# Attention: one score product per bank with the maximum in its contraction rows, the maxima turned and spread in two halves

### What is the reference?

```python
qkv = x @ W_attn.T + b_attn
q, k, v = jnp.split(qkv, 3, axis=2)
q, k, v = (to_heads(q), to_heads(k), to_heads(v))
q, k = _apply_rope(q, k, sin, cos)
scores = jnp.einsum('bhqd,bhkd->bhqk', q, k) / jnp.sqrt(jnp.float32(HS))
scores = jnp.where(causal, scores, -jnp.inf)
w = jax.nn.softmax(scores, axis=-1)
y = jnp.einsum('bhqk,bhkd->bhqd', w, v)
y = y.transpose(0, 2, 1, 3).reshape(Bx, Tx, Cx)
return y @ W_o.T + b_o
```

### Which lines change?

Each group of heads is now two pairs. The keys of a pair fill all 128 contraction rows: for each of the two heads, the high part twice, the low part, and 16 rows of ones. The queries beside them hold low part, high part and high part again, and in two of the rows that meet ones stand the high and low parts of the negated maximum. One product (two of half width for the last bank of a group) so gives a whole bank. The maxima reach those rows by way of a TensorE transpose, a ScalarE copy and four small transfers from SyncE, once for heads 0 to 7 and once for heads 8 to 15. The queries are spread by eight transfers instead of four. The order of work in a step changes on PE, ACT, DVE and SyncE: the first scores come ahead of the second query-key-value product, and the tail's products move to the end of the step, into another work bank.

```diff
-        st_ka = sb("at_st_ka", [P, NT, NH, 2, HS])
-        st_kb = sb("at_st_kb", [P, NT, NH, 2, HS])
+        st_k = sb("at_st_k", [P, NT, NH, 4, HS])
         qc = sb("at_qc", [P, NG, SEQ], F32R)
-        ka = [sb(f"at_ka{i}", [P, NG, SEQ], F32R) for i in range(2)]
-        kb = [sb(f"at_kb{i}", [P, NG, SEQ], F32R) for i in range(2)]
-        qm = [sb(f"at_qm{i}", [P, NG, 4, SEQ], F32R) for i in range(2)]
+        kp = [sb(f"at_kp{i}", [P, PAIRS, SEQ], F32R) for i in range(2)]
+        qp = [sb(f"at_qp{i}", [P, PAIRS, 2, SEQ], F32R) for i in range(2)]
         km = sb("at_km", [P, NG, 4, SEQ], F32R)
...
-        cb = sb("at_cb", [P, NT, 2, NH], BF16)
-        cz = sb("at_cz", [P, SEQ], BF16)
+        cb = sb("at_cb", [P, NT, 2, 2, PAIRS])
+        cz = [sb(f"at_cz{i}", [2 * PAIRS, SEQ], F32R) for i in range(2)]
...
-        ot = sb("at_ot", [P, NG, SEQ])
+        ot = [sb(f"at_ot{i}", [P, NG, SEQ]) for i in range(2)]
...
+        def maximum_rows(eng, par, g):
+
+            for e in range(2):
+                for c in range(2):
+                    eng.dma_start(qp[par][bass.ds(64 * e + MAX_ROW + c, 1), 4 * g:4 * g + 4, e, :].bitcast(F32),
+                                  cz[g][PAIRS * c + e:PAIRS * c + PAIRS:2].bitcast(F32)).then_inc(max_in[g], 16)
+
         def stage_low(eng, f, t):
 
             eng.wait_ge(st_hi, 4 * f + 2 * t + 2)
-            eng.tensor_tensor(st_q[:, t, :, 1, :].bitcast(F32R), m1[:, t, 0:NH, :], st_q[:, t, :, 0, :],
+            eng.tensor_tensor(st_q[:, t, :, 0, :].bitcast(F32R), m1[:, t, 0:NH, :], st_q[:, t, :, 1, :],
                               ALU.subtract).then_inc(st_lo[t], 1)
-            eng.tensor_tensor(st_kb[:, t, :, 0, :].bitcast(F32R), m1[:, t, NH:, :], st_ka[:, t, :, 0, :],
+            eng.tensor_tensor(st_k[:, t, :, 2, :].bitcast(F32R), m1[:, t, NH:, :], st_k[:, t, :, 0, :],
                               ALU.subtract).then_inc(st_lo[t], 1)
 
...
             def step(b, par, front, back, tail):
+                if back:
+                    for g in range(2):
+                        sp.wait_ge(cz_a, 2 * b + g + 1)
+                        maximum_rows(sp, par, g)
                 if not front:
                     return
                 f, new = b + 1, 1 - par
-                for copied, count, out, src, landed in ((hd_k, 4, km, ka[new], km_in), (hd_q, 2, qm[new], qc, qm_in)):
-                    sp.wait_ge(copied, count * f + count)
-                    if isinstance(b, int) and copied is hd_q:
-                        sp.wait_ge(masks, f + 2)
-                    for j in range(4):
-                        rows = slice(32 * j, 32 * j + 32)
-                        sp.dma_start(out[rows, :, j, :].bitcast(F32), src[rows].bitcast(F32)).then_inc(landed, 16)
+                keys = kp[new][:].rearrange("p (n i) s -> p n i s", i=2)
+                sp.wait_ge(hd_k, 4 * f + 4)
+                for j in range(4):
+                    sp.dma_start(km[bass.ds(32 * j, 32), :, j, :].bitcast(F32),
+                                 keys[bass.ds(64 * (j % 2), 32), :, j // 2].bitcast(F32)).then_inc(km_in, 16)
+                if isinstance(b, int):
+                    sp.wait_ge(masks, f + 2)
+                queries = qp[new][:].rearrange("p (n i) e s -> p n i e s", i=2)
+                sp.wait_ge(hd_q, 2 * f + 2)
+                for j in range(4):
+                    row, i, e = 64 * (j % 2), j // 2, j % 2
+                    sp.dma_start(queries[bass.ds(row, 2 * HS), :, i, e].bitcast(F32),
+                                 qc[bass.ds(32 * j, 2 * HS)].bitcast(F32)).then_inc(qm_in, 16)
+                    sp.dma_start(queries[bass.ds(row + 2 * HS, HS), :, i, e].bitcast(F32),
+                                 qc[bass.ds(32 * j + HS, HS)].bitcast(F32)).then_inc(qm_in, 16)
...
-            g.memset(st_kb[:, :, :, 1, :], 0.0).then_inc(prep, 1)
+            g.memset(st_k[:, :, :, 3, :], 1.0).then_inc(prep, 1)
...
-                def copy_group(s, n):
+                def copy_group(s, n, dst):
                     act.wait_ge(pv_ps, NG * s + n + 1)
-                    act.copy(ot[:, n, :], ps[:, PV_BANK, 0:SEQ]).then_inc(ot_a, 1)
+                    act.copy(dst[:, n, :], ps[:, PV_BANK, 0:SEQ]).then_inc(ot_a, 1)
...
-                    act.copy(st_ka[:, t].bitcast(F32R), k.unsqueeze(2).to_broadcast([P, NH, 2, HS])).then_inc(st_hi, 1)
+                    act.copy(st_q[:, t, :, 1, :].bitcast(F32R), q).then_inc(st_hi, 1)
+                    act.copy(st_k[:, t, :, 0:2, :].bitcast(F32R),
+                             k.unsqueeze(2).to_broadcast([P, NH, 2, HS])).then_inc(st_hi, 1)
...
                 def copy_k(t):
-                    for i, dst in ((1, ka[new]), (2, kb[new])):
-                        act.wait_ge(hd_ps, 6 * f + 3 * t + i + 1)
-                        act.copy(dst[:, :, t * P:(t + 1) * P],
-                                 ps[:, WORK + i].rearrange("p (g t) -> p g t", g=NG)).then_inc(hd_k, 1)
+                    for i in range(2):
+                        act.wait_ge(hd_ps, 6 * f + 3 * t + i + 2)
+                        act.copy(kp[new][:, 4 * i:4 * i + 4, t * P:(t + 1) * P],
+                                 ps[:, WORK + i].rearrange("p (g t) -> p g t", g=4)).then_inc(hd_k, 1)
+
+                def copy_maxima(g):
+                    act.wait_ge(cz_ps, 2 * b + g + 1)
+                    act.copy(cz[g][:], ps[0:2 * PAIRS, PV_BANK, 0:SEQ]).then_inc(cz_a, 1)
 
                 def exponentials(n):
                     for c in range(3):
@@ -725,29 +748,33 @@
                     bank_out(act.copy, ps, h_all, 4, h_a)
                     bank_out(act.copy, ps, h_all, 6, h_a)
                 if tail:
-                    copy_group(z, NG - 1)
-                if tail:
-                    act.wait_ge(yt_ps, z + 1)
-                    act.copy(flat(y_hi[:]), ps[:, WORK + 1, :]).then_inc(yhi_s, 1)
+                    copy_group(z, NG - 1, ot[new])
+                if back:
+                    copy_maxima(0)
                 if front:
                     stage(0)
                 if back:
-                    act.wait_ge(cz_ps, b + 1)
-                    act.copy(cz[0:32, :], ps[0:32, PV_BANK, 0:P].bitcast(BF16)).then_inc(cz_a, 1)
                     exponentials(0)
+                    copy_maxima(1)
                 if front:
                     copy_k(0)
+                if back:
+                    exponentials(1)
+                if front:
                     stage(1)
                 if back:
-                    exponentials(1)
-                    copy_group(b, 0)
+                    copy_group(b, 0, ot[par])
                 if front:
                     copy_k(1)
                 if back:
                     exponentials(2)
-                    copy_group(b, 1)
+                    copy_group(b, 1, ot[par])
+                if tail:
+                    act.wait_ge(yt_ps, z + 1)
+                    act.copy(flat(y_hi[:]), ps[:, WORK + 2, :]).then_inc(yhi_s, 1)
+                if back:
                     exponentials(3)
-                    copy_group(b, 2)
+                    copy_group(b, 2, ot[par])
 
...
+                def minus_maxima(g):
+
+                    top = cm[:, :, PAIRS * g:PAIRS * g + PAIRS]
+                    v.wait_ge(mx_v, UNITS * b + (UNITS // 2) * (g + 1))
+                    v.tensor_scalar(cb[:, :, g, 0, :].bitcast(F32R), top, -1.0, None, ALU.mult).then_inc(cb_v, 1)
+                    v.wait_ge(cb_v, 4 * b + 2 * g + 1)
+                    v.scalar_tensor_tensor(out=cb[:, :, g, 1, :].bitcast(F32R), in0=top, scalar=-1.0,
+                                           in1=cb[:, :, g, 0, :], op0=ALU.mult, op1=ALU.subtract).then_inc(cb_v, 1)
+
...
                     maxima(1)
+                    minus_maxima(0)
                 if front:
                     qkv_out(0)
-                if tail:
-                    for t in range(NT):
-                        v.wait_ge(ot_ps, NT * z + t + 1)
-                        acc = ps[:, WORK + t].rearrange("p (h d) -> p h d", h=NH)
-                        v.reciprocal(rc[:, t], acc[:, :, HS]).then_inc(rc_v, 1)
-                    for t in range(NT):
-                        acc = ps[:, WORK + t].rearrange("p (h d) -> p h d", h=NH)
-                        v.wait_ge(rc_v, NT * z + t + 1)
-                        v.tensor_tensor(yv[:, t].rearrange("p (h d) -> p h d", h=NH), acc[:, :, 0:HS],
-                                        rc[:, t].unsqueeze(2).to_broadcast([P, NH, HS]), ALU.mult).then_inc(y_v, 1)
                 if back:
...
-                if tail:
-                    v.wait_ge(yhi_s, z + 1)
-                    v.tensor_tensor(flat(y_lo[:]), ps[:, WORK + 1, :], flat(y_hi[:]).bitcast(F32),
-                                    ALU.subtract).then_inc(ylo_s, 1)
                 if back:
                     maxima(3)
-
-                    v.wait_ge(mx_v, UNITS * b + UNITS)
```

(177 more changed lines are left out.)

13 lines of the change are left out of this document (5 added, 8 removed).

### What did one profiled run look like?

The page is one execution under the profiler, slowest core; times in us unless marked ns, Lnnn a source line. Parts: engine busy times, 40 slices in busy tenths (PEclk is TensorE's granted clock), DMA queues, the critical chain, the costliest instruction groups (busy, mean ns, idle before and its releaser), DMA issues. The chain is left out here.

```text
span 650.9 us, 12294 instructions
## 1 busy us (share of the span) xinstructions
PE 487.6 (75%) x4016; PEld 373.0 (57%) x4031; DVE 448.5 (69%) x876; ACT 251.1 (39%) x472; POOL 268.3 (41%) x286
## 2 busy tenths in 40 slices
PE   0524575388999999999998286687839999999910
PEld 0423564255767676676755165465628888888800
DVE  7899958683958667595851377975627777777717
ACT  1312233126254462626435066166714434444400
POOL 0299965635425252543513213210024555555310
PEclk9856775689999999999999788778959999999975
DMA  5300002202020201202020231146532222222129
GB/s 126 100 1 1 0 0 78 56 9 65 1 67 1 65 21 43 64 0 64 0 65 1 72 136 60 32 130 246 153 119 65 81 73 81 73 81 72 50 81 330
DMA packets 29372, 44.99 MB, mean 69 GB/s; under 512 B 4833, under 2 KB 20961, under 8 KB 28833
## 3 DMA queue, kind: packets, MB, share of 16 engines
q1 hardware_dynamic: 22704, 26.03, 14.9%
q0 software_dynamic: 4464, 14.42, 6.5%
q10 hardware_dynamic: 2176, 4.19, 1.8%
HBM read 26.94 MB, written 9.31 MB: 56 GB/s over the span
## 5 line engine op out<-in xcount | busy, mean ns | idle before, releaser
L794 DVE TENSOR_REDUCE at_cm<-psum 128x2 f32<-128x512 f32 (+1 forms) x96 | 60.3, 681 | 48.6 <-remote 47.6
L683 POOL TENSOR_SCALAR_AFFINE_SELECT at_pt<-at_pt 128x512 f32<-128x512 f32 x64 | 42.8, 680 | 59.5 <-ACT at_pt L718 57.3
L718 ACT ACTIVATE at_pt<-psum 128x512 f32<-128x512 f32 x96 | 56.0, 601 | 18.6 <-PE psum L1005 16.0
L1748 POOL DMA_INDIRECT ex_xin<-x_scratch,fetch_i x39 | 37.8, 970 | 57.3 <-SPq L1659 38.0
L1799 PE MATMUL ex_ps<-w_all,ex_h_hi 128*128 x156 | 59.3, 414 | 0.4 <-issue 0.4
L1754 POOL DMA_INDIRECT y_scratch<-ex_y,place_i x39 | 38.4, 986 | 50.2 <-DVE ex_y L1877 50.2
L666 POOL TENSOR_TENSOR at_m<-at_qk,at_rope 128x256 f32<-128x256 f32 x32 | 33.3, 1063 | 54.4 <-DVE at_qk L802 54.4
L462 PE MATMUL psum<-s_a_re,s_zc 128*32 128x64 f32 x512 | 25.3, 297 | 40.2 <-DVE s_a_re L334 24.1
L1782 PE MATMUL ex_ps<-w_all,ex_x_hi 128*128 x156 | 50.6, 406 | 0.8 <-DVE ex_x_lo L1852 0.8
L1835 ACT CAST ex_h_hi<-ex_ps 128x512 fp32r<-128x512 f32 x39 | 22.9, 587 | 73.0 <-PE ex_ps L1789 73.0
L1862 DVE TENSOR_TENSOR ex_hb<-ex_ps,shared_place 128x512 f32<-128x512 f32 x39 | 27.0, 692 | 28.7 <-PE ex_ps L1789 16.0
(11 more groups left out here) (281 smaller groups left out, 1413.0 us busy)
## 6 DMA issues: line engine op xcount, KB each, us to landing
ro_wst<-in_rw SPq DMA_DIRECT2D x16, 512.0 KB, 3.7
at_km<-at_ka SPq DMA_DIRECT2D x32, 128.0 KB, 2.6
at_qm<-at_qc SPq DMA_DIRECT2D x32, 128.0 KB, 2.5
co_y<-y_scratch ACTq DMA_DIRECT2D x8, 512.0 KB, 7.4
x_scratch<-shared_place POOLq DMA_DIRECT2D x4, 512.0 KB, 3.0
shared_place<-in_b_all POOLq DMA_DIRECT2D x1, 2048.0 KB, 8.1
out<-h_all SPq DMA_DIRECT2D x8, 256.0 KB, 5.6
s_c_re<-in_x_t SPq DMA_DIRECT2D x2, 512.0 KB, 7.2
```

What stands on the lines that cost most here:

```text
L683: g.affine_select(out=d, in_=d, compare_op=ALU.is_ge, fill=0.0, base=0, pattern=[[0, 4], [1, P]], channel_multiplier=-1).then_inc(msk_g, 1)
L718: act.activation(pt[n % 2][:, c * 512:(c + 1) * 512], ps[:, SCORE + u % 4, :], ACT.Exp, scale=1.0 / math.sqrt(HS)).then_inc(ex_a, 1)
L794: v.tensor_reduce(dst, ps[:, SCORE + u % 4].rearrange("p (h k) -> p h k", h=4 if c == 0 else 2), AX_X, ALU.max).then_inc(mx_v, 1)
L1748: g.indirect_dma_start(out=xin[i % 2][:], out_offset=None, in_=x_dram, in_offset=bass.IndirectOffsetOnAxis(ap=fetch_i[:, i:i + 1], axis=0) ...
```

### What were the times without the change?

| | before |
|---|---|
| time, median of 3 runs | 648.07 us (647.8 to 650.69) |
| profiled execution | 652.64 us |
| span of its instructions | 650.9 us |
| mean granted TensorE clock | 0.883 |
| PE busy | 487.6 us (75%) |
| PE weight loads | 373.0 us (57%) |
| DVE (VectorE) busy | 448.5 us (69%) |
| ACT (ScalarE) busy | 251.1 us (39%) |
| POOL (GpSimd) busy | 268.3 us (41%) |

### What was predicted before the run?

TensorE was the bound, but its 5.4 us a step would be lost to a chain across engines of 27 to 29 us; steady steps gain about nothing, the ends 8 us: 648 - 8 = 640 us, range 624 to 656.

### What happened to the run time?

The edit cost 1.7% of the run time.

The changed kernel takes 659.59 us (median of 4 runs, 658.07 to 661.02) against 647.93 us before: a ratio of 1.017, 95% interval 1.0129 to 1.0211. It is slower by about 11.7 us, and lies outside the predicted range of 624 to 656 us. The profiled execution took 658.07 us and its span is 656.3 us.

A forecast was written before the change was run, and what follows sets the result against it.

The forecast's parts named there:

- nothing for the six steady steps: Steady steps: the engine-crossing chain was estimated at 27 to 29 us against 28.7 us, so a step gains about nothing.
- the two ends: Step without a tail about 3 us less, last back step about 5 us less; together 648 - 8 = 640 us.
- TensorE was the bound before, and loses work: Steady step: TensorE busy 27.89 of 28.7 us; twelve score banks at 0.45 us less each save 5.4 us.
- The saving is swallowed by a chain: Steady step: the new order makes a chain across engines, from VectorE's reductions to the next, of 27 to 29 us.
- Its first link: Start of the chain: twelve VectorE reductions with one query-key-value eviction between, about 11 us before the first group's last scores.
- the way to the other side: Gaps in TensorE's work lower its clock; with handoffs steady steps take 30.5 us, kernel 656 us; chance of slower 0.24.
- The transfers of the maxima are hidden: Steady step: the maximum transfers were to be hidden behind the reductions and the second query-key-value product; no size given.

### Why was the prediction wrong?

The prediction gave 640 us, faster by 8 us; the kernel takes 659.59 us, 1.7% slower than before. Its sum had two terms, nothing for the six steady steps and -8 us for the two ends, and both failed. The steps cost 12.2 us more: 7.8 us because the chain through a step is longer than the old step, and 4.4 us because the granted clock fell in some of them. The ends gained nothing. Together that is 20.2 us, about the 19.6 us between forecast and time.

**The main cause is the new order of work.** It ties three engines into a chain through each step that is 29.97 us long at full clock where the old step took 28.67 us. With the new operands and transfers but the old order the kernel took 637.98 us, 1.7% faster than before (0.9826, interval 0.9772 to 0.988), with steady steps of 27.25 us. The order alone thus costs about 22 us. At full clock the steps add up as follows (lengths within one execution differ by up to 0.3 us; the shortest is given):

| steady step at a granted clock of 1.00 | us |
|---|---|
| kernel before | 28.67 |
| new operands, old order | 27.25 |
| and the old sequence's normalisation and output product (the tail) at the end of the step | 28.54 |
| and ScalarE's second staging copies behind the second exponentials | 29.29 |
| and the first scores ahead of the second query-key-value product (the changed kernel) | 29.96 |

The three parts cost 1.3, 0.75 and 0.7 us in this sequence. None of them is the whole of it; the tail's place is the largest (with it went the place of a ScalarE copy, of the second turn of the maxima, of the third group of scores, and the work banks, which no run parted). They do not simply add: with the tail in its old place, the place of the first scores costs 1.1 us instead of 0.7. With the tail and the staging copies both put back, and only the first scores still ahead of the second product, the kernel took 653.54 us, with steps of 28.4 us at full clock.

**TensorE was the bound before, and loses work: right.** A full score bank went from 0.69 to 0.27 us. Twelve banks so free 5.0 us of issue, near the 5.4 us of the forecast; the busy time of a step fell by 4.1 us, from 27.88 to 23.74.

**The saving is swallowed by a chain: right in kind, too small in size.** The prediction put the chain at 27 to 29 us and its sum at the old step's length, so that six steps would gain nothing. It measured 29.97 us. That is 1.3 us over the old step; six of them make 7.8 us, as much as the whole gain forecast. This is the first term of the sum that failed: the chain was an estimate whose range reached to both sides of the old step, and the sum took zero for it. Its first link was right: the twelve reductions with what VectorE does between them take 11.0 us, from 222.45 to 233.41 us. The rest was named but not added up, and takes 19.0 us. In the full-clock step VectorE waits 2.74 us for ScalarE's staging copies, 3.09 us for the high part of the old sequence's output and 2.10 us for the output product, and then runs addition, statistics, normalisation and the next reduction nearly back to back. The prediction did not price that the staging copies wait behind three exponentials, which cost 0.75 us. ScalarE's timeline in that step:

```profile
239.74 1.60 ACT L741 ACTIVATE at_pt<-psum 128x512 f32<-128x512 f32 x3
...
241.48 0.66 ACT L722 CAST at_st_k<-at_m 128x512 fp32r<-128x512 f32 x1
```

**The ends gain 8 us: wrong, the second term of the sum that failed, and as large a miss as the chain.** The prediction took 3 us off the first step with scores, because the tail is missing there; the step is 33.19 us long instead of 30.75, 2.4 us more. The long wait in it is TensorE's for the first mask, in the changed kernel (first row) and in the one before (second row); the bracket gives the idle time before and what ended it:

```profile
149.60 1.51 PE L1061 MATMUL psum<-at_pt,at_v 128*32 128x256 f32 x16 [5.50 <-POOL at_pt L701]
152.04 0.86 PE L1019 MATMUL psum<-at_pt,at_v 128*32 128x256 f32 x16 [2.37 <-POOL at_pt L683]
```

In both kernels GpSimd clears the query buffer for 3.5 us before it masks the first exponentials, and it starts to mask 21.1 us after the step's first reduction, 20.4 us in the kernel before. TensorE, with lighter products, is through with its work earlier and waits 5.50 us instead of 2.37 us. The granted clock was 0.50 from 147 to 153 us, and the sixteen matmuls behind the wait took 1.51 us instead of 0.86. No run took the clearing away, so what it costs is not shown. The last part, from the first reduction of step 7 on, gained 2.4 us of the expected 5. The ends gave nothing together.

**The granted clock, named as the way to the other side: it happened, and is the second part of the loss.** The prediction named a step of 30.5 us with a lower clock and gaps, left it out of its sum, and came to 656 us by it (its own 8 us for the ends would make that 651). The six steady steps took 30.7 us on average, so that this rival had the steps right and missed by its ends. In the profiled execution three of the six had a mean granted clock of 0.94 to 0.95 and took 30.67 to 31.73 us against 29.97: some 4 us of the 12.2 us that six steps lost. The windows of the changed kernel around the fall (busy PE, PEld, DVE, ACT, POOL, clock):

```profile
259.00:261.00 2.00, 1.24 (x5) 0.58 (x5) 2.00 (x5) 0.00 (x0) 0.88 (x1) 1.00 0.02 6
261.00:263.00 2.00, 1.01 (x4) 0.54 (x4) 2.00 (x4) 1.26 (x3) 0.39 (x1) 0.90 0.01 2
263.00:265.00 2.00, 2.00 (x6) 1.71 (x7) 1.21 (x3) 1.26 (x3) 1.04 (x2) 0.50 0.00 0
265.00:267.00 2.00, 2.00 (x11) 1.49 (x10) 0.79 (x2) 0.00 (x0) 0.03 (x1) 0.75 0.00 0
```

TensorE is busy for 1.24 and 1.01 of two times 2 us, with short waits on reductions and then on a transfer between its products; the clock then stands at 0.50, the lower level of 1.2 GHz, just when the second query-key-value product runs. VectorE waits for this product for 1.92 us, where it waits 0.47 us in the step at full clock. The step before has 1.26 and 0.96 us of work in the same place and no fall, and the times of the kernel come in two groups, 658.07 and 658.26 against 660.92 and 661.02 us, with mean clocks of 0.892 and 0.884 against 0.874 and 0.876. The Trainium skill, page "TensorE: Matmul & The Clock Gate", section "What's actually happening", says that a monitor sets the array's clock by how busy the array has been; the trace agrees in that the fall follows 4 us with 2.25 us of work, and that no fall came, in the execution profiled, when the product was moved to fill that place (steps of 29.3 to 29.6 us, all at 1.00). But the work of the last 4 us does not settle it: with the tail put back and the first scores ahead, the clock fell in one step in the course of 4 us with 1.98 us of work, and in the next it stayed at 1.00 through as much. Nor does the amount of work in a step: the old order with the same light products has TensorE busy for 22.9 of 27.25 us and keeps 1.00 in every steady step. What decides between two such steps stays open.

**The transfers of the maxima are hidden: right in effect.** They are not behind the second product, as the prediction had it, for the first scores now stand ahead of that product, and TensorE waits 0.94 us for them in a steady step. Yet with two transfers instead of four the wait changed its name to VectorE's reduction and the step stayed at 29.96 us, the kernel at 660.57 us.

What stays open besides: how often the clock falls over many executions, since one of each kernel was profiled; and why the old order stops at 27.25 us exactly: TensorE's four waits there, 4.1 us together, are on a vector addition, on GpSimd's masks and on the keys' transfer, and no run took one of them away.

### What carries over to other kernels?

When a kernel is bound by one engine that is busy nearly all the time, taking work from it gains only up to the next chain; price that chain link by link, as a sum with one number, before counting on "about nothing", and price the ends of a pipeline in the same way: their 8 us were missed as well. Change operands and order in separate steps: here the operands alone gave -1.7%, the order on top of them +3.4%, and a measurement of both together shows only a loss of 1.7%. A long wait with a name on it need not be on the chain: look at what the instruction after it would have waited for.

### What did the runs show of the hardware that was not expected?

The granted clock went to its lower level (0.50) behind waits of at most about 1 us each, after 4 us in which TensorE was busy for 2.25 us. Waits of the same length in the same place did not bring it each time: in the step before, TensorE was busy for 2.22 us of 4 and the clock stayed at 1.00. A reorder that is worth 0.75 us a step at full clock gave no gain by itself: with it the clock fell in four of five steady steps (0.94, 30.4 to 30.8 us).

SyncE's queue is busy for 0.57 us with a transfer of 4 KB of maxima and for 0.60 us with one of 64 or 128 KB of queries: the eight transfers of the queries occupy it from 248.14 to 253.2 us. At these sizes it is their number and not their bytes that sets when the last one leaves.
